# State-space loop: statistics in the prologue, the split kept in PSUM, the residual on TensorE

### What is the reference?

```python
x = x + _L0_attn_b_ref(_layernorm(x, axis=-1), ...)

def _L0_attn_b_ref(x, W_in, conv_w, conv_b, W_x, W_dt, b_dt, A_log, D, W_out):
    x_in, res = jnp.split(x @ W_in, 2, axis=-1)                  # 512 and 512
    x_conv = silu(_causal_dw_conv(x_in, conv_w, conv_b))         # 4 taps
    dt, Bm, Cm = jnp.split(x_conv @ W_x, [DT_RANK, DT_RANK + N_STATE], axis=-1)   # 16, 16, 16
    delta = jax.nn.softplus(dt @ W_dt + b_dt)
    A = -jnp.exp(A_log)
    # for every channel and each of 16 states n:
    #   h_t = exp(delta_t * A_n) * h_(t-1) + delta_t * B_t,n * x_t
    #   y_t = sum over n of C_t,n * h_t,n
    y = _selective_scan(x_conv, delta, A, Bm, Cm, D)             # + x_conv * D
    return y * silu(res) @ W_out
```

### What does the change do?

The layer norm's statistics of halves 1 to 15 are computed before the loop: their rows are loaded into buffers that the loop uses only later, and GpSimd starts the loop when they are done. The three-part split takes no VectorE work: the projection for B and C stays in its PSUM bank, TensorE adds minus the high part (by a matrix with minus ones), ScalarE reads the rest, and so again. The residual rows are added on TensorE by a matmul with the identity, and ScalarE copies the sum to a tile `yo` that is stored. `FILLS` gets a new order, with the bank written beside each fill. On VectorE the first scan of a step goes ahead of the gated product, and the product with C follows the second scan. GpSimd takes other 6 of the 16 C products.

```diff
-    BY_POOL = (1, 4, 6, 9, 12, 14)
+    BY_POOL = (1, 4, 7, 10, 13, 15)
-    FILLS = {0: b_of(9) + c_of(1), 1: (("turn", 0), ("turn", 1)), 2: (("project", 0),) + b_of(10), 3: b_of(11) + c_of(2),
...
-             12: (("convolve", 2),), 14: (("convolve", 3),), 16: (("gate", 0),), 17: (("gate", 1),),
-             18: (("xdbl", 0),), 20: (("xdbl", 1),), 21: (("delta", 0), ("out", 0)), 22: (("delta", 1), ("out", 1)),
-             23: (("delta", 2), ("out", 2)), 24: (("delta", 3), ("out", 3)), 25: b_of(0, 1), 26: b_of(2, 3),
...
+    FILLS = {0: (("back", 0, 0), ("back", 1, 1)), 1: (("turn", 0, 0), ("turn", 1, 1)), 2: (("b", 6, 0), ("b", 7, 1)),
...
+             17: (("gate", 0, 0),), 18: (("gate", 1, 1),), 20: (("xdbl", 0, 0), ("gate", 2, 1)), 21: (("gate", 3, 1),),
+             22: (("delta", 0, 1),), 23: (("delta", 1, 1),), 24: (("delta", 2, 1),), 25: (("b", 0, 1), ("delta", 3, 0)),
+             26: (("b", 1, 1), ("c", 0, 0)), 27: (("b", 2, 1), ("out", 0, 0)), 28: (("b", 3, 1), ("out", 1, 0)),
+             29: (("b", 4, 1), ("out", 2, 0)), 30: (("b", 5, 1), ("out", 3, 0)), 31: (("c", 1, 1), ("c", 2, 0))}
...
+        room = [hc[:, r].rearrange("p a (t d) -> p (a t) d", d=D) for r in range(RING)]
+        room += [tile[:, 1, 2 * i:2 * i + 2].rearrange("p a (t d) -> p (a t) d", d=D) for tile in (delta, du, xc) for i in range(2)]
+        room += [yg[:, :, :], yo[:, :, :], xr[:, :, :]]
...
         # loads and stores
+            for G in range(1, NH):
+                eng.dma_start(room[G - 1], x_rows[G]).then_inc(x_seen, 16)
...
         # GpSimd, ahead of its loop
             softplus(0, 1)
+            eng.wait_ge(stats_ready, 2)
...
         # ScalarE
+                elif name == "out":
+                    if k == 0:
+                        after(eng, y_stored, 16 * G)
+                    eng.activation(yo[:, k], src[:, 0:D], ACT.Copy).then_inc(done, 1)
...
             def high(G):
...
-                eng.activation(parts[0:3 * BC, G % 2], xd[0:3 * BC, :], ACT.Copy).then_inc(high_ready, 1)
+                eng.activation(parts[0:3 * BC, G % 2], side[0:3 * BC, b], ACT.Copy).then_inc(high_ready, 1)
+                eng.activation(xd[3 * BC:XD, :], side[3 * BC:XD, b], ACT.Copy).then_inc(dt_ready, 1)
             def middle(G):
-                eng.wait_ge(rest_ready, 2 * G + 2)
-                for r in (BC, 2 * BC):
-                    ins = eng.activation(parts[r:r + BC, G % 2], rest[r:r + BC, :], ACT.Copy)
-                ins.then_inc(mid_ready, 1)
+                eng.wait_ge(mid_left, G + 1)
+                eng.activation(parts[0:3 * BC, G % 2], side[0:3 * BC, bank_of(G, "xdbl", 0)], ACT.Copy).then_inc(mid_ready, 1)
+
+            def low(G):
+                b = bank_of(G, "xdbl", 0)
+                eng.wait_ge(low_left, G + 1)
+                eng.activation(parts[0:3 * BC, G % 2], side[0:3 * BC, b], ACT.Copy).then_inc(side_read[b], 1)
...
         # TensorE
+            def xdbl(G, kbs):
+
+                b = bank_of(G, "xdbl", 0)
+                if kbs[0] == 0:
+                    eng.wait_ge(xc_ready, G + 1)
+                    bank_free(G, "xdbl", 0)
+                for kb in kbs:
+                    mm = eng.matmul(side[0:XD, b], w_x[:, kb], xc[:, G % 2, kb], start=kb == 0, stop=kb == KI - 1,
+                                    skip_group_check=True)
+                if kbs[-1] == KI - 1:
+                    mm.then_inc(side_done[b], 1)
+
+            def take_off(G, minus, ready, left):
+
+                eng.wait_ge(ready, G + 1)
+                eng.matmul(side[0:3 * BC, bank_of(G, "xdbl", 0)], minus[0:3 * BC, :], parts[0:3 * BC, G % 2],
+                           start=False, stop=True, skip_group_check=True).then_inc(left, 1)
...
+                    eng.wait_ge(xr_loaded, 16 * (G + 1))
+                    eng.matmul(dst[:, 0:D], ident[:, :], xr[:, k], start=True, stop=False)
                     for c in range(KI):
                         mm = eng.matmul(dst[:, 0:D], yg_cols[:, c, k * P:k * P + P], w_out[:, c],
-                                        start=c == 0, stop=c == KI - 1)
+                                        start=False, stop=c == KI - 1)
...
+                if H < NH - 1:
+                    if s == 21:
+                        xdbl(H + 1, range(KI // 2, KI))
+                    if s == 22:
+                        take_off(H + 1, minus_mid, high_ready, mid_left)
+                    if s == 23:
+                        take_off(H + 1, minus_low, mid_ready, low_left)
...
         # VectorE, ahead of the loop
-            norm(1)
-            norm_shift(1)
+            for G in range(1, NH):
+                eng.wait_ge(x_seen, 16 * (NH - 1))
+                last = norm(G, room[G - 1])
+            last.then_inc(ln_steps, 1)
+            norm_sums(1, OTHER_ROWS)
+            norm_shift(1, OTHER_ROWS)
...
         # VectorE, a step
+                if m < LAST:
+                    scan(m, 0)
                 if s == ADD_LAG and H >= 1:
                     gated(2 * H - 1)
                 if s == NS + ADD_LAG and H < NH:
                     gated(2 * H)
-                if m < LAST:
-                    scan(m, 0)
-                if 1 <= m <= LAST:
-                    if (m - 1) // STEPS % 2 == 0:
-                        keep_carry(m - 1)
-                    if not by_pool(m - 1):
-                        times_c(m - 1)
+                if 1 <= m <= LAST and (m - 1) // STEPS % 2 == 0:
+                    keep_carry(m - 1)
                 if m < LAST:
                     scan(m, 1)
-                for name, k in fills_of(H, s - READ_AFTER):
-                    if name == "out":
-                        add_rows(goal(H, name, k), k)
-                if H < NH - 1:
-                    if s == 21:
-                        below_high(H + 1)
-                    if s == 24:
-                        low(H + 1)
-                    if H + 2 < NH:
-                        if s == 11:
-                            norm(H + 2)
-                        if s == 16:
-                            norm_shift(H + 2)
+                if 1 <= m <= LAST and not by_pool(m - 1):
+                    times_c(m - 1)
```

More of the change, by code:

```diff
@@ L1205, in has @@
             return 1 <= H <= NH
-        if name == "back" or (name in ("b", "c") and s < NS):
+        if name == "back":
+            return 1 <= H <= NH
+        if name in ("b", "c") and s < NS:
             return 0 <= H < NH
@@ L1210, in fills_of @@
     def fills_of(H, s):
-        return [t for t in FILLS.get(s, ()) if has(H, s, *t)]
+        return [(name, k) for name, k, b in FILLS.get(s, ()) if has(H, s, name, k)]
     def goal(H, name, k):
         if name in ("b", "c"):
[L1216 to L1224, removed]
+            return H if k >= (EARLY_B if name == "b" else EARLY_C) else H + 1
+        return H - 1 if name in ("out", "back") else H + 1
+    bank_no, uses = {}, [0, 0]
+    for name, k, b in FIRST:
+        bank_no[0, name, k] = (b, uses[b])
+        uses[b] += 1
     for H in range(NH + 1):
         for s in sorted(FILLS):
-            for name, k in fills_of(H, s):
-                fill_no[goal(H, name, k), name, k] = len(fill_no)
+            for name, k, b in FILLS[s]:
+                if has(H, s, name, k):
+                    bank_no[goal(H, name, k), name, k] = (b, uses[b])
+                    uses[b] += 1
     def by_pool(m):
@@ L1266, in state_space_block @@
         xt = sb("xt", [P, TB, D])
[L1267 to L1271, removed]
+        stats = sb("stats", [P, NH * TB, 6])
+        mv = sb("mv", [P, NH * TB, 2])
+        inv = sb("inv", [P, NH * TB])
+        inv_sq = sb("inv_sq", [P, NH * TB])
+        shift = sb("shift", [P, NH * TB])
         u_cols = sb("u_cols", [P, KD, CH])
@@ L1341, in _ @@
             eng.dma_start(w_out[:, :, :], w["b_out"].rearrange("(k p) n -> p k n", p=P)).then_inc(weights_in, 16)
-            for G in range(NH):
+            for G in range(1, NH):
+                eng.dma_start(room[G - 1], x_rows[G]).then_inc(x_seen, 16)
+            wait_filled(eng, 0, "turn", 1)
+            eng.dma_start(xt[:, :, :], x_rows[1]).then_inc(x_loaded, 16)
+            eng.wait_ge(stats_ready, 2)
+            eng.dma_start(xr[:, :, :], x_rows[0]).then_inc(xr_loaded, 16)
+            for G in range(1, NH + 2):
                 if G + 1 < NH:
@@ L1347, in _ @@
                     eng.dma_start(xt[:, :, :], x_rows[G + 1]).then_inc(x_loaded, 16)
[L1348 to L1353, removed]
+                if G < 2:
+                    continue
+                wait_filled(eng, G - 2, "out", TB - 1)
+                if G - 1 < NH:
                     eng.dma_start(xr[:, :, :], x_rows[G - 1]).then_inc(xr_loaded, 16)
-            for G in (NH - 2, NH - 1):
                 for t in range(TB):
[L1357 to L1361, removed]
+                    wait_taken(eng, G - 2, "out", t)
+                eng.dma_start(y_rows[G - 2], yo[:, :, :]).then_inc(y_stored, 16)
```

(76 more changed lines are left out.)

132 lines of the change are left out of this document (54 added, 78 removed), and 3 rows, old and new, of the table FILLS.

### What did one profiled run look like?

How to read it: one execution, slowest core, us unless ns; L and a number is a source line. 1 busy time by engine, 2 the same in 40 slices (tenths; PEclk the granted TensorE clock), 3 DMA queues, 4 the chain that set the end, 5 groups by cost and what they waited for, 6 DMA issues and landing times. The chain is left out here.

```text
span 4611.4 us, 48411 instructions
## 1 busy us (share of the span) xinstructions
PE 3689.5 (80%) x16458; PEld 2462.6 (53%) x16458; DVE 2842.3 (62%) x4292; ACT 1865.1 (40%) x2852; POOL 2259.3 (49%) x1173
## 2 busy tenths in 40 slices
PE   6999999972999977787777777777777867469999
PEld 3555555571766644454445454544444546456666
DVE  4545454368311117888888888888888887761111
ACT  3332222220211126666666666666656652112111
POOL 0000000000333317888888888888888883023332
PEclk8999999955799988898888889888888876559999
DMA  1000010050244410000000000000000003304443
GB/s 58 28 28 27 28 36 23 19 189 5 49 120 119 120 40 10 5 14 14 14 10 14 5 14 14 14 14 14 10 5 14 10 10 97 102 12 103 121 119 72
DMA packets 187655, 198.73 MB, mean 43 GB/s; under 512 B 37585, under 2 KB 174161, under 8 KB 187489
## 3 DMA queue, kind: packets, MB, share of 16 engines
q1 hardware_dynamic: 162912, 162.01, 11.3%
q0 software_dynamic: 24576, 34.62, 4.1%
HBM read 145.14 MB, written 51.45 MB: 43 GB/s over the span
## 5 line engine op out<-in xcount | busy, mean ns | idle before, releaser
L1404 POOL TENSOR_TENSOR b_hc<-b_du,b_b_all 128x1024 f32<-128x1024 f32 x512 | 1213.1, 2395 | 182.4 <-PE b_ps_y L1682 182.4
L1533 ACT ACTIVATE b_ps_a<-b_delta,b_a_log 128x512 f32<-128x512 f32 x1024 | 696.7, 690 | 687.5 <-DVE b_hc L1775 684.7
L1682 PE MATMUL b_ps_y<-b_ident,b_hc 128*128 128x128 f32 x4096 | 592.2, 292 | 66.3 <-POOL b_hc L1414 66.0
L1682 PEld LDWEIGHTS b_ps_y<-b_ident,b_hc 128*128 128x128 f32 x4096 | 524.6, 152 | 223.7 <-POOL b_hc L1414 118.2
L1775 DVE TENSOR_TENSOR_SCAN b_hc<-b_ps_a,b_carry,b_hc 128x512 f32<-128x512 f32 x512 | 627.6, 1267 | 18.0 <-POOL b_hc L1404 17.2
L1775 DVE TENSOR_TENSOR_SCAN b_hc<-b_ps_a,b_hc 128x512 f32<-128x512 f32 x512 | 601.9, 1210 | 11.2 <-POOL b_hc L1404 10.7
L1414 POOL TENSOR_TENSOR b_hc<-b_hc,b_c_some 128x1024 f32<-128x1024 f32 x192 | 453.9, 2364 | 125.5 <-DVE b_carry L1781 83.5
L1790 DVE TENSOR_TENSOR b_hc<-b_hc,b_ps_c 128x1024 f32<-128x1024 f32 x320 | 388.1, 1213 | 131.1 <-PE b_ps_c L1689 115.0
L228 POOL TENSOR_TENSOR a_sq<-a_hs 128x1024 f32<-128x1024 f32 x16 | 30.9, 1933 | 793.1 <-DVE a_hs L496 793.1
L360 PE MATMUL a_ring<-a_h,a_w_mlp 128*128 128x512 f32 x768 | 347.7, 614 | 0.0
L281 ACT ACTIVATE a_g<-a_ring,a_table 128x512 f32<-128x512 f32 x96 | 66.0, 687 | 466.1 <-PE a_ring L360 466.1
(11 more groups left out here) (371 smaller groups left out, 6437.8 us busy)
## 6 DMA issues: line engine op xcount, KB each, us to landing
f_w<-in_f_w SPq DMA_DIRECT2D x32, 1024.0 KB, 7.7
g_w<-in_f_w SPq DMA_DIRECT2D x32, 1024.0 KB, 7.5
a_xt<-in_x SPq DMA_DIRECT2D x16, 512.0 KB, 3.7
a_xr<-in_x SPq DMA_DIRECT2D x16, 512.0 KB, 4.7
x<-a_yt SPq DMA_DIRECT2D x16, 512.0 KB, 3.2
f_xt<-x SPq DMA_DIRECT2D x16, 512.0 KB, 4.5
rows_tab<-f_xn SPq DMA_DIRECT2D x16, 512.0 KB, 3.2
b_xt<-x SPq DMA_DIRECT2D x16, 512.0 KB, 3.8
```

The lines of the kernel that those rows point to most:

```text
L1404: eng.tensor_tensor(hc[:, u % RING], du[:, Hu % 2, 2 * i:2 * i + 2], b_all[:, n].unsqueeze(1).broadcast_to([P, 2, CH]), ALU.mult).then_inc ...
L1533: eng.activation(ps_a[:, q % BANKS], delta[:, H % 2, 2 * i + j], ACT.Exp, scale=a_log[:, 2 * i + j, n:n + 1]).then_inc(a_ready, 1)
L1682: mm = eng.matmul(ps_y[:, t, j * P:j * P + P], hc[:, m % RING, j, t * P:t * P + P], ident[:, :], start=False, stop=m % NS == NS - 1, is_tr ...
```

### How fast was the old version?

| | us |
|---|---|
| median of 3 runs | 4615.55 (4614.21 to 4621.15) |
| the profiled execution, time / span | 4613.28 / 4611.4 |
| TensorE busy | 3689.5 (80% of the span) |
| VectorE busy | 2842.3 (62%) |
| ScalarE busy | 1865.1 (40%) |
| GpSimd busy | 2259.3 (49%) |
| GpSimd, `du * b`, 512 of them | 1213.1, 2.395 each |
| GpSimd, product with C, 192 of them | 453.9, 2.364 each |
| VectorE, scans, 1024 of them | 1229.5, 1.210 and 1.267 each |
| loading a chunk of rows (512 KB), issue to landing | 3.8 |

### What did the forecast say?

GpSimd was taken as the floor: 112 us a half plus three or four of waits, 115 to 116, saving 270 us over about 15 halves, against 5 to 10 us in the prologue: 4,350 us, range 4,295 to 4,415.

### What happened to the run time?

New time over old: 0.956, so faster.

| | before | changed |
|---|---|---|
| median | 4616.03 us (4614.21 to 4621.15, 4 runs) | 4417.73 us (4400.38 to 4421.18, 4 runs) |
| profiled execution, time / span | 4613.28 / 4611.4 | 4400.38 / 4398.6 |
| VectorE busy | 2842.3 | 2644.7 |
| GpSimd busy | 2259.3 | 2247.4 |
| a half, mean of 15 between marks in the trace | 132.6 | 117.8 |

The ratio is 0.956 (0.9535 to 0.9588, 95%): 198 us less. The mark is the product `b_du<-b_delta,b_xc` that GpSimd makes for the second pair of groups in the third step of each half. The profiled executions differ by 212.9 us, and the marks account for it: 15 halves x 14.8 us = 222.0 less, 7.9 us lost ahead of half 0's mark, 1.4 us after the last one. The profiled execution of the changed kernel is the fastest of its four; the others took 4415 to 4421, so what is read from its trace is some 17 us more favourable than the median.

The account below looks back on a forecast made before the run.

Parts of the forecast that it names:

- this stall: VectorE in the state-space loop: a 4-element statistic took 6.24 us a half, and scans stand still behind it.
- The order in VectorE's step: VectorE in the loop: one scan goes ahead of the gated product, which came 3.7 us late; no gain of its own given.
- The split: VectorE in the loop: two subtractions took 3.71 us and held scans; moving the split frees about 4 us a half.
- The residual sum on TensorE: Loop: moving the residual sum from VectorE to TensorE was counted as 2 us less of VectorE a half.
- The late projection: TensorE in the loop: the silu comes late behind held scans, so TensorE stands 11.6 us before the projection.
- I expect 115 to 116 us a half: Each half of the loop: GpSimd's 112 us plus remaining waits, saving 18 us a half in about 15 halves, 270 us.
- GpSimd's own work: GpSimd in the loop: busy 112.0 us a half, left unchanged by the change and taken as the floor.
- the waits that stay: GpSimd in the loop: three or four us a half remain, from VectorE's slow even halves and the split's queued round trips.
- The prologue: Ahead of the loop: statistics of 15 chunks, 21 us on VectorE behind their loads, mostly hidden; 5 to 10 us lost.
- The danger named for the slower side: Split's three reads in the loop: queue waits of some 7 us each, plus 57 us of exposed loads; about 4,700 us.

### Why was the prediction right in kind and a little too hopeful?

The kernel went from 4616.0 to 4417.7 us, ratio 0.956 (0.9535 to 0.9588). Forecast were 4,350 us and a range of 4,295 to 4,415: the direction held, the gain was 198 us in place of 266, and the time lies 3 us above the range.

**The main cause, as shown.** The largest single part is a block between VectorE and GpSimd. Once a half (14 of the 16), VectorE had a 4-element operation of the layer norm's statistics with two SBUF inputs, while GpSimd ran its products back to back; it ended only when GpSimd paused, 6.3 us later, and then GpSimd in turn stood 5.6 us (in the half read) for the scan behind it. Moving the statistics ahead of the loop alone took 95 us off (4519.5). Replacing just these operations by one-input ones of the same size, in the same places, took 93 us off (4520.9; the operation fell from 6282 to 131 ns). Putting one such 4-element operation, which nobody waits for, into 14 halves of the changed kernel cost 98.6 us (4516.3), with 95.7 us of it as the operation's own time. The prediction put this stall first among what starts GpSimd's waits, and that was right; it did not say why 4 elements take 6.2 us.

**The order in VectorE's step, a term that had been mentioned without a price.** One scan ahead of the gated product, and the product with C after the second scan: undone in the changed kernel it cost 45 us (4463.0); added to the kernel with the statistics ahead it gave 39 (4480.2). The prediction let one scan go ahead of the gated product and did not speak of the product with C; it had no sum for either.

**The split.** The prediction took it that 4 us a half leave VectorE with the split's subtractions, and that scans stand still behind them. With the three subtractions replaced by one-input operations of the same size, after the statistics' ones, the kernel gained 20.6 us, 1.3 a half. The two that the prediction named took 1.7 us each in place of 0.7: blocked by 1.0 on average, where the statistic was blocked by 6.

**The residual sum on TensorE.** It was counted as 2 us less of VectorE a half. Back on VectorE the kernel took 4409.7 us (4398 to 4416), not more than changed: VectorE at 101 us a half has room, and the operation, with one operand in PSUM, took 0.40 to 0.43 us each time beside a busy GpSimd.

**The late projection.** "TensorE stands 11.6 us before the projection" was taken as part of the harm. It was an effect of the stall: with the statistics moved away alone, it fell from 164 us to 47 in the 15 halves. And what is left of it is no cost by itself: in a kernel with the statistics moved and VectorE's new order, the projection fill set one step later took it away wholly, and the kernel took 16 us more (4496.2 against 4480.2).

**The step that failed: "I expect 115 to 116 us a half".** It took 117.8 on average, so 14.8 us a half were saved, not 18 (the mean before was 132.6, not the 133.3 of the one half read), in 15 halves 222 in place of 270. GpSimd's own work was right at 111.1 (112 forecast). The term that was too small is the waits that stay: they were put at three or four microseconds, for VectorE's steps and the split's round trips, and measured 6.7, nearly all for TensorE's sums. Their size goes with TensorE's granted clock. Two halves at 0.95 took 114.4 and 114.5 us, that is 3.4 of waits, as forecast; the other 13, at 0.87 to 0.91, took 116.8 to 120.5. In the longest half the clock fell to the lower of its two levels for 20 us with TensorE busy for 14.45 of the 15 us before, and only behind that did GpSimd wait for sums, 4.8 us in three pieces, which the short half with the same instructions does not have. The prediction compared TensorE's busy time, 102 us, with 112 and took it as room, and had no term for the clock of the engine that GpSimd still waits for. The estimate from the short halves, about 50 us for the whole kernel, is the size of the 48 that the halves fell short; no run held the clock alone to show it. These sums are of the profiled execution of 4400.4 us; the median lies 17 above it. The runs' spread, 21 us where the kernel before had 7, stays unexplained: their mean clocks (0.866 to 0.873) do not put them in order.

**The prologue.** 5 to 10 us were forecast for 15 chunks' loads and statistics ahead of the loop, and 7.9 measured at the loop's first mark. The size was right by luck, since the reason was another: VectorE had finished all sums at 1728.9 us, and then stood 28.7 us for the last step, which was in ScalarE's queue behind the first gates.

**The danger named for the slower side** (three waits of 7 us a half in the split's round trips between TensorE and ScalarE) did not come: TensorE's matmuls waited for them 0.6 us at most, and GpSimd's longest wait in the half read was 2.4 us.

About 40 of the 198 us have no single owner. Statistics (95), VectorE's order (39) and cheaper subtractions (20.6) add up to 155; the rest lies in the new order of the fills, their fixed banks, the choice of GpSimd's C products or how these work together, and was not taken apart.

### What carries over to other kernels?

When GpSimd runs elementwise work back to back, look in VectorE's rows for small operations with absurd durations: here each one with two SBUF inputs took until GpSimd next paused, 6 to 7 us for 4 elements. Move it out, give it one input (0.13 us here), or have one operand in PSUM (0.42 us for 256 columns, never stretched). After the bounding engine's waits are cut, price the rest by the engine that it now waits for, at the clock that engine gets. And try the order of two operations in one queue before moving work between engines: here the order gave about 40 us, and moving the residual sum nothing.

### What did the runs show of the hardware that was not expected?

- The blocked VectorE operation is not let in between GpSimd's instructions. In the two cases read it waited through the rest of one product of 2.3 us and two or three more (7.44 us at most for 4 elements), and ended 0.01 to 0.02 us after GpSimd's last one. The Trainium skill's page "SBUF — State Buffer", section "Summary: rules for kernel authors", has the second to issue blocked until the first finishes; here it waited for the whole run of them, and the measurement decides.
- Redundant matmuls, 42 a half, cost nothing in the median (4417.2 against 4417.7 us): the granted clock was 0.95 to 0.97 in eight of 15 halves, which took 116.5 to 117.0 us, and 0.87 to 0.92 in the others, which took 121.7 to 123.6. Without them two of 15 halves were at 0.95, and took 114.4 and 114.5 us.
- The granted clock fell to the lower of its two levels for 20 us although TensorE had been busy for 14.45 of the 15 us before and had not waited longer than 0.64 us at a time in them. In another half the same instructions ran on at the full clock.
- A load of 512 KB landed 6.8 to 8.3 us after its issue when fifteen followed one another (medians by buffer), at 377 to 386 GB/s in eight slices of 2.4 us in a row, and 3.8 us alone.
